# The turned sum and the last direction move to the two banks of C, and the residual sum is opened ahead of the last transposes

### What is the reference?

```python
def mamba_dir(xz, conv_w, conv_b, x_proj_w, dt_w, dt_b, A_log, Dp):
    x, z = jnp.split(xz, 2, axis=1)
    ...
    y = selective_scan(x, delta, A, Bm, Cm)   # h = h * exp(delta*A) + delta*x*B;  y = sum_n h * C
    y = y + Dp[None, :, None] * x
    return y * silu(z)
...
# directions: forward, backward, and over slices (pixels in the order (m, s) in place of (s, m))
y = y_f + y_b + y_s
out = jnp.einsum('od,bdl->blo', out_proj_w, y)
...
x = x + _L2_conv_ref(_gn(x), ...)
x = x + _L3_conv_ref(_gn(x), ...)
```

### Which lines change?

`back_of_two` and `back_of_last` write banks 4 and 5 instead of 0 and 1, and `back_of_two` waits for the last copy of C instead of the last but one scan. The two matmuls that open the residual sum write banks 0 and 1 instead of 2 and 3, wait for the last but one scan, and stand in TensorE's program directly behind `back_of_two`, ahead of the transposes of the last two products; before, each stood ahead of one half of `back_of_last`. The readers follow to the new banks. The 16 matmuls of `keep_busy` go to bank 3 behind a wait for the last scan, and the first matmuls of the next block wait for the copies of x3 and for the gating.

```diff
@@ -728,19 +728,25 @@
 
             def back_of_two():
 
-                pe.wait_ge(S("scan"), DIRS * NI - 1)
+                pe.wait_ge(S("c_copied"), DIRS * NI)
                 for b in range(2):
                     some = ident.rearrange("p (s b m) -> p b s m", s=2, b=2)[:, b]
                     for c in range(2 * QUADS):
-                        mm(ps[:, b, STEP * c:STEP * c + STEP], y01[:, P * c:P * c + P], some, start=(c == 0), stop=False, skip_group_check=True)
+                        mm(ps[:, 4 + b, STEP * c:STEP * c + STEP], y01[:, P * c:P * c + P], some, start=(c == 0), stop=False, skip_group_check=True)
 
             def back_of_last(b):
                 pe.wait_ge(S(f"y_turned{b}"), 1)
                 for c in range(QUADS):
                     m = P // SLICES * c
-                    last = mm(ps[:, b, :].rearrange("p (s m) -> p m s", s=SLICES)[:, m:m + P // SLICES], y_t[:, HALF * b + P * c:HALF * b + P * c + P],
+                    last = mm(ps[:, 4 + b, :].rearrange("p (s m) -> p m s", s=SLICES)[:, m:m + P // SLICES], y_t[:, HALF * b + P * c:HALF * b + P * c + P],
                               ident, start=False, stop=(c == QUADS - 1), is_transpose=True, skip_group_check=True)
                 last.then_inc(S("y_back"), 1)
+
+            def open_sums():
+
+                pe.wait_ge(S("scan"), DIRS * NI - 1)
+                for h in range(2):
+                    mm(ps[:, h, :], ident, x2r[:, half(h)], stop=False, skip_group_check=True)
 
             def skip(n):
 
@@ -771,6 +777,7 @@
                         pe.wait_ge(S("y01"), 2)
                     if (k, n) == (DIRS - 1, NI - 2):
                         back_of_two()
+                        open_sums()
                     if k * NI + n < DIRS * NI - 1:
                         pe.wait_ge(S("hc"), k * NI + n + 1)
                         collect(hc_ring[:, n % RING], first=(k in (0, DIRS - 1) and n == 0), last=((k, n) == (1, NI - 1)))
@@ -780,30 +787,24 @@
             collect_half(final, 0, last=True).then_inc(S("y_half"), 1)
             pe.wait_ge(S("hc_last"), 1)
             collect_half(final, 1, last=True).then_inc(S("y_half"), 1)
-            pe.wait_ge(S("scan"), DIRS * NI)
-
-            def open_sum(h):
-
-                mm(ps[:, 2 + h, :], ident, x2r[:, half(h)], stop=False, skip_group_check=True)
-
-            open_sum(0)
             back_of_last(0)
-            open_sum(1)
             back_of_last(1)
             for b in range(2):
                 pe.wait_ge(S("gated"), b + 1)
                 for h in range(2):
-                    last = mm(ps[:, 2 + h, :].rearrange("p (s b m) -> p b s m", b=2, m=STEP_HALF)[:, b], w_out[:],
+                    last = mm(ps[:, h, :].rearrange("p (s b m) -> p b s m", b=2, m=STEP_HALF)[:, b], w_out[:],
                               gated[:, HALF * b + TQ * h:HALF * b + TQ * h + TQ], start=False, stop=(b == 1), skip_group_check=True)
                     if b == 1:
                         last.then_inc(S("mamba"), 1)
 
 
-            keep_busy(16, 0)
+            pe.wait_ge(S("scan"), DIRS * NI)
+            keep_busy(16, 3)
             pe.wait_ge(S("ld_conv"), LD_CONV)
 
             def offset_row(h, ky):
                 if ky == 0:
+                    pe.wait_ge(S("x3"), 2)
                     pe.wait_ge(S("image_v"), 2 * h + 2)
                     pe.wait_ge(S("image_s"), h + 1)
                 return mm(ps[0:XY_ROWS, h, :], w_conv[:, ky], image[0:3 * C, ky + 16 * h:ky + 16 * h + 16, 1:1 + C],
@@ -812,6 +813,7 @@
             def spread_xy(n):
                 h, t = STEPS[n]
                 if n == 0:
+                    pe.wait_ge(S("gated"), 2)
                     pe.wait_ge(S("tail_ready"), 1)
                     pe.wait_ge(S("coord"), 1)
                     rows, sel, src = WHOLE, sel_whole, coord
@@ -1177,12 +1179,12 @@
             ve.wait_ge(S("zs"), 1)
             for b in range(2):
                 ve.wait_ge(S("y_back"), b + 1)
-                tt(gated[:, half(b)].rearrange("p (s m) -> p s m", s=SLICES), ps[:, b, :].rearrange("p (s m) -> p s m", s=SLICES),
+                tt(gated[:, half(b)].rearrange("p (s m) -> p s m", s=SLICES), ps[:, 4 + b, :].rearrange("p (s m) -> p s m", s=SLICES),
                    by_step_half(zs, b), ALU.mult).then_inc(S("gated"), 1)
 
             def summed(h):
                 ve.wait_ge(S("mamba"), h + 1)
-                return ps[:, 2 + h, :]
+                return ps[:, h, :]
 
             normalize(3, summed)
 
@@ -1464,7 +1466,7 @@
             for h in range(2):
                 ac.wait_ge(S("mamba"), 2)
                 ac.wait_ge(S("sums"), h + 3)
-                ac.activation(x3r[:, half(h)], ps[:, 2 + h, :], ACT.Copy).then_inc(S("x3"), 1)
+                ac.activation(x3r[:, half(h)], ps[:, h, :], ACT.Copy).then_inc(S("x3"), 1)
             ac.wait_ge(S("gn_var"), 4)
             ac.activation(small[:, 131:132], small[:, 130:131], ACT.Sqrt).then_inc(S("gn_std"), 1)
```

### Where does the old version spend its time?

One profiled execution on the slowest core, in us unless ns is written; L12 is line 12 of the kernel. 1 busy time (PEld: TensorE's weight loads), 2 busy tenths in 40 slices (PEclk: granted clock), 3 DMA queues, 4 the chain that ended last, 5 costly groups with the idle time before them and its releaser, 6 DMA issues.

```text
span 242.1 us, 3209 instructions; the slowest of 8 cores (240.6 to 242.1 us)
## 1 busy us (share of the span) xinstructions
PE 187.8 (78%) x1103; PEld 123.6 (51%) x1103; DVE 192.9 (80%) x282; ACT 138.1 (57%) x230; POOL 129.4 (53%) x92
## 2 busy tenths in 40 slices
PE   5899986478899999997584654565564879999893
PEld 4788764366466675227352332343442559754330
DVE  3649999835787436889999999999999997695972
ACT  2079620029699636376688667786565773425730
POOL 6236696611676521031799999976676675211000
PEclk9999999999999998897589999999999799999999
DMA  6698000000000000001270250000000000000000
GB/s 124 111 238 237 9 0 0 7 3 4 0 0 3 5 0 0 3 1 27 59 173 0 38 139 0 0 0 0 3 3 0 0 0 3 0 0 0 0 3 11
DMA packets 7629, 7.28 MB, mean 30 GB/s; under 512 B 4660, under 2 KB 5752, under 8 KB 7480
## 3 DMA queue, kind: packets, MB, share of 16 engines
q1 hardware_dynamic: 7464, 7.01, 12.7%
q10 hardware_dynamic: 144, 0.01, 0.0%
HBM read 4.33 MB, written 0.07 MB: 18 GB/s over the span
## 4 chain that ended last, share of the span: by engine, by line
PE 35%; DVE 34%; issue 22%; ACT 6%; DMA 1%; DVEq 0%; ACTq 0%
PE ps L434 33%; DVE ps L875 13%; DVE arena L875 11%; DVE arena L1164 3%; PE ps L580 2%; DVE arena L1091 1%; DMA xh<-in_xh 1%; ACT arena L1324 1%; ACT arena L1347 1%; DVE arena L1093 1%; DVE arena L1085 1%; DVE small L1050 1%; ACT L1402 1%; ACT L1329 1%; ACT arena L1284 1%
## 5 line engine op out<-in xcount | busy, mean ns | idle before, releaser
L1509 POOL TENSOR_TENSOR arena<-arena 128x512 f32<-128x512 f32 (+4 forms) x64 | 112.1, 1761 | 69.7 <-DVE arena L1016 17.6
L434 PE MATMUL ps<-arena 128*32 128x128 f32 (+5 forms) x366 | 66.6, 390 | 7.2 <-DVE arena L875 4.3
L1164 DVE TENSOR_TENSOR_SCAN arena<-arena,ps 128x1024 f32<-128x1024 f32 x23 | 52.6, 2287 | 2.9
L434 PE MATMUL ps<-arena,sel_bc 128*128 128x512 bf16 x96 | 27.9, 411 | 34.4 <-DVE arena L1164 29.4
L434 PEld LDWEIGHTS ps<-arena 128*128 128x128 f32 (+4 forms) x366 | 39.1, 162 | 27.0 <-issue 12.7
L1442 ACT ACTIVATE arena<-arena,a_neg 128x1024 f32<-128x1024 f32 x24 | 27.6, 1150 | 18.6 <-DVE arena L1164 17.5
L434 PEld LDWEIGHTS ps<-cst,arena 128*128 128x128 f32 x248 | 29.4, 155 | 5.1 <-issue 1.3
L875 DVE TENSOR_TENSOR ps<-arena,ps 128x1024 f32<-128x1024 f32 (+1 forms) x27 | 31.8, 1179 | 0.1
L434 PEld LDWEIGHTS ps<-arena,sel_bc 128*128 128x128 bf16 x96 | 7.9, 102 | 46.7 <-DVE arena L1164 30.5
L434 PE MATMUL ps<-cst,arena 128*128 128x128 f32 (+1 forms) x248 | 31.6, 277 | 0.0
L434 PE MATMUL ps<-mean_of 128*128 128x128 f32 x156 | 24.9, 318 | 4.8 <-issue 2.9
(11 more groups left out here) (153 smaller groups left out, 204.7 us busy)
## 6 DMA issues: line engine op xcount, KB each, us to landing
arena<-arena SPq DMA_DIRECT2D x10, 256.0 KB, 4.0
arena<-in_bias SPq DMA_DIRECT2D x1, 1280.0 KB, 8.6
sel_bc<-in_sel_bc SPq DMA_DIRECT2D x1, 512.0 KB
cst<-in_cst SPq DMA_DIRECT2D x1, 387.5 KB, 5.3
grid<-in_grid SPq DMA_DIRECT2D x1, 384.0 KB, 5.2
arena<-in_woff SPq DMA_DIRECT2D x4, 72.0 KB, 3.6
xh<-in_xh SPq DMA_DIRECT2D x1, 192.0 KB, 3.0
sel_xy<-in_sel_xy SPq DMA_DIRECT2D x1, 192.0 KB, 6.3
```

The lines of the kernel that those rows point to most:

```text
L434: return pe.matmul(o, l, r, start=start, stop=stop, **k)
L1164: ve.tensor_tensor_scan(states, decay, add, 0.0, ALU.mult, ALU.add).then_inc(S("scan"), 1)
L1509: return gp.tensor_tensor(o, a, b, op)
```

### How long did it take before?

| | |
|---|---|
| median of three runs | 244.07 us |
| profiled execution, its own time | 243.93 us |
| its span, slowest core (all cores 240.6 to 242.1) | 242.1 us |
| TensorE matmul busy | 187.8 us (78%) |
| VectorE busy | 192.9 us (80%) |
| ScalarE busy | 138.1 us (57%) |
| GpSimd busy | 129.4 us (53%) |
| chain that ended last: TensorE, VectorE, issue | 35%, 34%, 22% |

### What was predicted before the run?

The prediction took TensorE, in backlog, to set the pace: +2.04 us in the backlog, -0.4 from the first opener, -0.2 from the second, about +1.4 on 244.07, giving 245.5 us (244.8 to 246.1).

### Faster or slower?

The edit hardly moved the run time (+0.4%).

Twelve runs of each: 244.21 us before (243.38 to 244.93) and 245.25 us after (244.48 to 249.83, the highest being one disturbed run that the comparison leaves out). The ratio is 1.004, with a 95% interval of 1.0024 to 1.0057: the change costs 0.98 us (0.59 to 1.39), that is 244.21 times the ratio less one. The forecast was 245.5 us, worked out from 244.07 us before.

A forecast was written before the change was run, and what follows sets the result against it.

The forecast's parts named there:

- The main cause, as forecast: TensorE after the last spread of B and C: a backlog, no wait for data; both residual matmuls there delay the end.
- The way to the other side that the prediction named: Last transposes: openers fill hidden waits for GpSimd's products, only removal counts, 0.6 to 1.0 us less; no own chance given.
- One reading of the prediction: TensorE's unbroken run, 197.65 to 205.86 us: 72 matmuls, the transposes of four products and 32 records turning back y01.
- The residual matmuls would delay the transposes by 2.04 us.: Ahead of the last transposes: each residual matmul takes 1.02 us, so the transposes end at 207.90 instead of 205.86.
- The other banks cannot start the turning back of the sum of the first two directions (y01) sooner.: Turning back of y01: waiting for copied C instead of the scan gains nothing, transposes ahead fill TensorE until about 200.5.
- What is taken out behind is worth 0.4 and 0.2 us.: Behind the last transposes: removing the first opener before the turning back saves 0.4 us, the second before the projection 0.2.

### Why was the prediction nearly right, and where its sum was off?

**The main cause, as forecast.** The two matmuls that open the residual sum, which stood behind the last transposes, were put ahead of them, into a stretch where TensorE is behind its inputs. There they cost all that they displace. The whole kernel became 0.98 us slower (0.59 to 1.39), the stage from the first of the last transposes to the first statistics 0.86 us longer (12.33 to 13.19 us). With them put back behind and all else of the change kept, the kernel takes 244.35 us (ratio to the kernel before 1.0001, 0.9982 to 1.0019) and the stage 12.17 us. With them left out altogether the stage is 11.43: they cost 1.76 us ahead and 0.74 behind.

**That it is a backlog and not the place as such** is shown by taking the backlog away. Without the 16 matmuls that turn back the sum of the first two directions, at a granted clock of 1.00 in both, the stage is 11.96 us with the residual matmuls behind and 10.95 with them ahead. The same move that costs 1.02 us in the full kernel gains 1.01 there. The way to the other side that the prediction named (the unbroken matmuls hide waits for GpSimd, about 243.3 us) is thus a real mechanism that this kernel is not in. In the kernel before, GpSimd's last product is ready at 204.08 us and its transposes come at about 204.9; the last half of that product, which VectorE makes, is ready at 204.78 (the line below), and its four transposes come at about 205.4 (an estimate: 205.86, the end of the run, less four records of 0.114 us).

```profile
204.09 0.69 DVE L875 TENSOR_TENSOR arena<-arena 128x512 f32<-128x512 f32 x1
```

One reading of the prediction was wrong without touching its sum: the unbroken run holds the transposes of five products and not of four (72 records less the 32 of the turning back are 40, eight a product: 24 ahead and 16 behind).

**Time and direction.** Forecast 245.5 us (244.8 to 246.1), measured 245.25, slower by 0.4% (0.24 to 0.57%). The likeliest class, slower by over 0.5% with a chance of 0.60, did not come; the measured ratio lies in the class within 0.5%, which had 0.33. The time came closer than its change did: the forecast added 1.4 us to 244.07, and the measured 0.98 us came on top of 244.21, so 0.14 us of the error was made up by luck. The stage grew by 0.86 us and not by 1.4, and three terms of the sum make the difference.

- *The residual matmuls would delay the transposes by 2.04 us.* This was the term most off: it measured 1.76 us (ScalarE's first copy 9.42 us into the stage, and 7.66 with them put back). The step took the busy time of a pair of records, 1.02 us, as what the pair displaces. But busy time overlaps with the next matmul: in the kernel before, such a pair starts at 205.70 and the next matmul at 206.56, 0.86 later, 0.16 before the busy time of the pair is over. What a matmul displaces here is the distance between weight loads, 0.42 to 0.43 us a record, about 1.71 for four; the changed kernel shows it:

```profile
204.15 0.19 PEld L434 LDWEIGHTS ps<-x2r,cst 128*128 128x128 f32 x1 [0.24 <-issue]
204.57 0.19 PEld L434 LDWEIGHTS ps<-x2r,cst 128*128 128x128 f32 x1 [0.24 <-issue]
205.00 0.14 PEld L434 LDWEIGHTS ps<-cst,arena 128*128 128x128 f32 x1 [0.24 <-issue]
205.43 0.25 PEld L434 LDWEIGHTS ps<-cst,arena 128*128 128x128 f32 x2 [0.29 <-issue]
```

The Trainium skill, page "TensorE: Matmul & The Clock Gate", sections "Single matmul latency" and "Back-to-back issue gap", keeps the same two things apart: by the first, a single bf16 matmul of 512 columns takes (398 + 512) / 2.4 = 379 ns, an estimate from its formula, while the second gives about 216 ns as the isolated gap from one to the next. The trace agrees in kind for f32, with 1.02 us busy for a pair and 0.86 to the next matmul.

- *The other banks cannot start the turning back of the sum of the first two directions (y01) sooner.* They could, by 0.16 us: the unbroken 72 records of transposes and turning back take 8.05 us with the new banks and the residual matmuls put back behind, and 8.21 in the kernel before. The step looked only at when the transposes ahead end, about 200.5, and overlooked that weights are loaded earlier than their matmul starts (the first load of the run at 197.44 us, its matmul at 197.65). In the kernel before the loads stood still from 200.20 to 200.30, for a scan that ended at 200.27.
- *What is taken out behind is worth 0.4 and 0.2 us.* The first residual matmul had held the turning back of the last direction; that term measured 0.45 less 0.07, 0.38 us, as forecast. The second measured 0.29 us up to the projection and 0.08 behind it, 0.37 instead of 0.2, as the projection now starts 0.05 us after the end of the first gating product (0.34 before), with no matmul in front of it, and the two gating products follow each other directly.

Together: forecast +2.04 - 0.4 - 0.2 = +1.4, measured +1.76 - 0.16 - 0.38 - 0.37 = +0.85 (0.86 in the trace). All that follows moved along and took as long as before, 32.1 and 32.2 us. The remaining 0.1 us between the stage and the 0.98 us of the whole is inside the interval of the latter.

### What carries over to other kernels?

Before moving work "ahead, where the engine has time", read whether the engine there waits for its inputs or is behind them: an unbroken run of records whose inputs were ready earlier is a backlog, and each insertion into it moves the end by all that it displaces (here 1.76 us). Price an insertion by the distance of neighbouring starts or weight loads, not by busy time: here 0.43 us against 0.51 a record. And a wait ahead of a matmul also stopped, here, the weight load that would have run early: the wait for a scan that ended at 200.27 us cost 0.16 us of TensorE's unbroken run.

### What did the runs show of the hardware that was not expected?

Leaving out work made the kernel slower. Without the 16 matmuls that turn back the first two directions, the kernel before took 245.67 us against 244.19. In the traced execution, the slowest of eight at 247.59 us, TensorE had then done 24 transposes in 2.78 us, and stood still for 2.40 us. Within the 16 transposes that followed the granted clock went to 0.50 (1.2 GHz), on seven of the eight cores. On the slowest it was 0.50 from 206 to 209 us and the stage took 13.44 us, against 11.96 on the core whose clock stayed full. With 8 matmuls of no use in the place of the missing ones the clock was 1.00 on all eight cores, the stage 11.96 or 11.97 on all of them, and the kernel took 244.37 us.

The Trainium skill, page "TensorE: Matmul & The Clock Gate", section "Part 4: PE-mode transpose", says that transposes do not count as TensorE being busy the way matmuls do. This trace agrees as far as it goes: between the last spread of C and the fall there were transposes and standstill only. No run here separates the two, and on one core the clock stayed full through the same sequence.
